# A fused attention and FFN block: the first chunk's q tiles behind its FFN, its attention under the second chunk's tiles, v dense, q loads on two queues

### Which function is being tuned?

```python
xn = layernorm(x)                                   # x: 1 x 16384 x 4096
q = einsum('bse,edh->bsdh', xn, Wq) + bq            # 32 heads, d = 128
k = einsum('bse,edh->bsdh', xn, Wk) + bk            # 8 heads
v = einsum('bse,edh->bsdh', xn, Wv) + bv
k, v = repeat(k, 4, axis=-1), repeat(v, 4, axis=-1)
scores = einsum('bsdh,bseh->bsde', q, k) / sqrt(128)   # per token, 128 x 128
attn = softmax(scores, axis=-1)
attn_out = einsum('bsde,bseh->bsdh', attn, v).reshape(x.shape)
w = unpack4(qweight) * scales + zeros               # 4096 x 4096, two weights in an int32
ffn = xn @ w.T + 2 * (xn @ lora_A.T) @ lora_B.T
out = x + attn_out + ffn
```

### What was edited?

The order of the tiles is other: the first chunk's two q tiles come after its eight FFN tiles, and the second chunk runs K, K, Q, Q, F0, V, V, F1 to F7. The first chunk's attention starts in the second chunk's first K tile (slot 232, before slot 120), the second one's in its second V tile (slot 333, before 312). The 64 query weight loads are summed one per 2.5 slots from slot 32 on, before one per slot from slot 12. v lies with one row of 1024 tokens per head in `vch` (before: nine values per token side by side), so its writes and the memset of the ones are dense and the value matmul reads it with a stride. Of a window's eight q loads four are issued by GpSimd. At the start the q bias is loaded before x, and TensorE no longer waits for the memset of `vch`. The LoRA down projection follows K1 and uses a `g` bank.

```diff
-FPRE = 2
 TILES = ([(0, "K", 0), (0, "K", 1), (0, "V", 0), (0, "V", 1)]
-         + [(0, "F", f) for f in range(FPRE)]
+         + [(0, "F", f) for f in range(8)]
          + [(0, "Q", 0), (0, "Q", 1)]
-         + [(0, "F", f) for f in range(FPRE, 8)]
-         + [(1, "K", 0), (1, "K", 1), (1, "V", 0), (1, "V", 1), (1, "Q", 0), (1, "Q", 1)]
-         + [(1, "F", f) for f in range(8)])
+         + [(1, "K", 0), (1, "K", 1), (1, "Q", 0), (1, "Q", 1), (1, "F", 0),
+            (1, "V", 0), (1, "V", 1)]
+         + [(1, "F", f) for f in range(1, 8)])
...
-SA = [AT[(c, "Q", 1)] * 16 + 8 for c in range(2)]
+SA = [AT[(1, "K", 0)] * 16 + 8, AT[(1, "V", 1)] * 16 + 13]
...
-WQ0 = 12
+WQ_SLOT = [32 + (5 * n) // 2 for n in range(NWQ)]
...
+WQ_SUM = {s: n for n, s in enumerate(WQ_SLOT)}
+WQ_STORE = {s + 1: n for n, s in enumerate(WQ_SLOT)}
+WQ_LOAD = {(WQ_SLOT[n - NWST] + 1 if n >= NWST else WQ_SLOT[0] - 6 + n): n for n in range(NWQ)}
...
-_b = AT[(0, "F", 7)] * 16
+_b = AT[(0, "Q", 1)] * 16
...
-                                    vch[:, tok * 9:tok * 9 + 9],
+                                    vch[:, tok:tok + 8 * CHT + 1:CHT],
...
             pe.wait_ge(init_v, 1)
-            pe.wait_ge(init_p, 1)
...
-                        dst = vch[:, b * 512 * 9:(b + 1) * 512 * 9].rearrange(
-                            "p (t n) -> p t n", n=9)[:, :, g]
+                        dst = vch[:, g * CHT + b * 512:g * CHT + b * 512 + 512]
...
+            def load_window(s):                      # GpSimd
+                at = window(s + 1, 0)
+                if at is None:
+                    return
+                c, w, W = at
+                if w % 8 == 0:
+                    for j, n in enumerate(stg_count(c, w // 8)):
+                        p.wait_ge(d_stg[j], 16 * n)
+                if W == 0:
+                    p.wait_ge(att0, 1)
+                if W >= 4:
+                    p.wait_ge(bdone, 4 * (W - 3))
+                for t in range(4, 8):
+                    dst, src = q_diagonal(W % 4, c * CHT + 16 * w, t)
+                    p.dma_start(out=dst, in_=src).then_inc(d_winp[W % 4], 16)
...
-            p.memset(vch[:, :].rearrange("p (t n) -> p t n", n=9)[:, :, 8], 1.0).then_inc(init_p, 1)
+            p.memset(vch[:, 8 * CHT:9 * CHT], 1.0).then_inc(init_p, 1)
...
-                for t in range(8):                   # SyncE, load_window
+                for t in range(4):
...
                 if l == 8:
-                    e.wait_ge(ogt, 8)
+                    e.wait_ge(wsumd, NWQ)
+                    for j in range(NWSUM):
+                        e.wait_ge(d_wqs[j], 16 * (NWQ // NWSUM))
...
+            e.dma_start(out=bqrow, in_=bqin).then_inc(d_bq, 16)
+            e.dma_start(out=ident[:], in_=ident_in).then_inc(d_set, 16)
+            e.dma_start(out=bv[:], in_=bvin).then_inc(d_set, 16)
             e.dma_start(out=xt[0], in_=xin[0:128, :]).then_inc(d_x[0], 16)
             e.dma_start(out=xt[1], in_=xin[128:256, :]).then_inc(d_x[1], 16)
-            e.dma_start(out=ident[:], in_=ident_in).then_inc(d_set, 16)
-            e.dma_start(out=bv[:], in_=bvin).then_inc(d_set, 16)
-            e.dma_start(out=bqrow, in_=bqin).then_inc(d_bq, 16)
```

More of the change, by code:

```diff
@@ L341, in build_program @@
         d_win = [sem("d_win%d" % i) for i in range(4)]
+        d_winp = [sem("d_winp%d" % i) for i in range(4)]
         d_row = [sem("d_row%d" % i) for i in range(2)]
@@ L363, in xcol, with q_diagonal @@
             return xnT[:, k * CHT + t0: k * CHT + t0 + n]
+        def q_diagonal(b, t0, t):
+            dst = qbd[8 * t:8 * t + 8, b * 2048:(b + 1) * 2048].rearrange(
+                "p (r x) -> p r x", r=2)[:, :, t * 128:(t + 1) * 128]
+            return dst, qd[t0 + t:t0 + 16:8, :].rearrange("r (g d) -> g r d", d=128)
         def window(s, back):
@@ L392, in transposes @@
             def transposes(l, g):
-                if l >= 8 and l % 8 == 0 and g == 0:
-                    pe.wait_ge(rmaxd, 4 * NW)
                 if g == 0:
@@ L414, in scores_a @@
                 if q == 0:
[L415 to L419, removed]
+                    pe.wait_ge(d_win[W % 4], 96 * (W // 4 + 1))
+                    pe.wait_ge(d_winp[W % 4], 64 * (W // 4 + 1))
+                    if W == 0:
+                        pe.wait_ge(att0, 1)
+                        pe.wait_ge(xte_d, 32)
+                        pe.wait_ge(xte_a, 32)
                 Q = 4 * W + q
@@ L443, in scores_b @@
                     pe.wait_ge(expd, Q - 1)
-                if w == 0 and q == 0:
-                    pe.wait_ge(l1ready, 2 * (c + 1))
                 b, r = W % 4, q // 2
@@ L504, in gemm_rows @@
                     pe.wait_ge(gfree, u - 2)
+                if part == 0 and half == 0 and p == 0 and tt - 1 == AT[(c, "K", 1)]:
+                    pe.wait_ge(l1ready, 2 * c + 1 + r % 2)
                 if part == 0 and kind == "K" and idx == 0 and r == 0:
@@ L533, in gemm_v @@
                     pe.wait_ge(gfree, u - 1)
+                if part == 0 and r == 0 and p == 0 and tt - 1 == AT[(c, "K", 1)]:
+                    pe.wait_ge(l1ready, 2 * c + 2)
                 if p == 0 and r % 2 == 0 and part == 0:
@@ L555, in lora_down @@
                 pe.wait_ge(d_aaug, 16)
-                if c:
-                    pe.wait_ge(expd, 4 * NW * c)
+                nxt = 8 * (AT[(c, "K", 1)] + 1)
                 for b in range(2):
                     ins = None
+                    pe.wait_ge(gfree, nxt - 2 + b)
                     for k in range(32):
-                        ins = pe.matmul(b_bank[b][0:17, :], abf[:, k * 17:(k + 1) * 17],
+                        ins = pe.matmul(g_bank[(nxt + b) % 3][0:17, :], abf[:, k * 17:(k + 1) * 17],
                                         xcol(k, b * 512, 512), start=(k == 0), stop=(k == 31))
@@ L603, in pe_program @@
                 lora_up(s)
-                if s < NS and i == 15 and TILES[tt][1:] == ("V", 1):
+                if s < NS and i == 15 and TILES[tt][1:] == ("K", 1):
                     lora_down(TILES[tt][0])
@@ L685, in first_pass @@
                         if c and idx == 0 and m == 0:
-                            v.wait_ge(avdone, NW * c)
+                            v.wait_ge(avdone, NW)
                         if u == AT[(0, "V", 0)] * 8:
                             v.wait_ge(init_p, 1)
-                        dst = vch[:, b * 512 * 9:(b + 1) * 512 * 9].rearrange(
-                            "p (t n) -> p t n", n=9)[:, :, g]
+                        dst = vch[:, g * CHT + b * 512:g * CHT + b * 512 + 512]
                         v.tensor_scalar(dst, bank, bv[:, g:g + 1], None,
@@ L721, in lora_rows @@
                 for c in range(2):
-                    if s == AT[(c, "V", 1)] * 16 + 16:
+                    if s == AT[(c, "K", 1)] * 16 + 16:
+                        nxt = s // 2
                         for b in range(2):
@@ L727, in lora_rows @@
                             v.tensor_scalar(l1[0:17, b * 512:(b + 1) * 512],
-                                            b_bank[b][0:17, :], 2.0, None,
+                                            g_bank[(nxt + b) % 3][0:17, :], 2.0, None,
                                             ALU.mult).then_inc(l1ready, 1)
@@ L749, in xt_rows @@
                     m = l % 8
-                    v.wait_ge(gdone, AT[(0, "F", 7)] * 8 + (m // 2) * 2 + 2)
+                    v.wait_ge(gdone, AT[(0, "Q", 1)] * 8 + (m // 2) * 2 + 2)
                 m = l % 8
@@ L756, in sum_heads @@
             def sum_heads(s):
-                n = s - WQ0
-                if not 0 <= n < NWQ:
+                if s not in WQ_SUM:
                     return
+                n = WQ_SUM[s]
                 o = (n % NWST) * 2048
@@ L792, in dve_program @@
                 first_pass(s)
+                lora_rows(s)
                 copy_row_max(s)
@@ L798, in dve_program @@
                 second_pass(s)
-                lora_rows(s)
-                sum_heads(s)
                 for l, g in TGROUPS.get((s, 1), ()):
@@ L809, in dve_program @@
                         xt_rows(l, g)
+                sum_heads(s)
         def act_program(a):
@@ L864, in xt_rows @@
                 if l >= 8 and g == 1:
-                    a.wait_ge(gdone, AT[(0, "F", 7)] * 8 + (m // 2) * 2 + 2)
+                    a.wait_ge(gdone, AT[(0, "Q", 1)] * 8 + (m // 2) * 2 + 2)
                 dst = xnT[:, :].rearrange("p (k t) -> p k t", t=CHT)[
@@ L951, in partial_heads, with clear_windows @@
                                 wst[:, o + 1536:o + 2048], ALU.add).then_inc(wpart, 1)
[L953 to L959, removed]
+            def load_window(s):
[6 more added lines that the diff above has]
+                        p.wait_ge(d_stg[j], 16 * n)
+                if W == 0:
+                    p.wait_ge(att0, 1)
[4 more added lines that the diff above has]
+                    p.dma_start(out=dst, in_=src).then_inc(d_winp[W % 4], 16)
+            def clear_windows():
+                p.wait_ge(xtp, 64)
```

(34 more changed lines are left out.)

### What does the profiler show before the change?

One profiled execution on the slowest core, in us unless ns is written; L12 is line 12 of the kernel. 1 busy time (PEld: TensorE's weight loads), 2 busy tenths in 40 slices (PEclk: granted clock), 3 DMA queues, 4 the chain that ended last, 5 costly groups with the idle time before them and its releaser, 6 DMA issues.

```text
span 2557.6 us, 39506 instructions; the slowest of 8 cores (2449.5 to 2557.6 us)
## 1 busy us (share of the span) xinstructions
PE 2098.7 (82%) x12800; PEld 1026.6 (40%) x12800; DVE 1151.1 (45%) x1850; ACT 656.2 (26%) x881; POOL 464.9 (18%) x396
## 2 busy tenths in 40 slices
PE   0777478899988888778866799899988888889998
PEld 0433133344444444334323443334544444444443
DVE  2523357531465556545335401221566666653441
ACT  0620001110243434333123400000344434432230
POOL 1013233322001111112331100100001111124333
PEclk9988798999998898888988899999999999989999
DMA  8569989843223333233566644212223333336542
GB/s 169 191 151 298 253 250 312 272 142 133 84 83 98 110 104 117 89 109 121 144 214 201 166 87 79 67 70 83 70 81 116 97 107 93 115 113 185 166 149 78
DMA packets 197368, 355.95 MB, mean 139 GB/s; under 512 B 97458, under 2 KB 116274, under 8 KB 180787
## 3 DMA queue, kind: packets, MB, share of 16 engines
q1 hardware_dynamic: 191396, 319.46, 39.5%
q0 software_dynamic: 5776, 33.98, 8.0%
HBM read 319.64 MB, written 67.11 MB: 151 GB/s over the span
## 4 chain that ended last, share of the span: by engine, by line
PE 39%; SPq 23%; DMA 21%; DVE 6%; issue 6%; ACT 3%; POOL 1%; DVEq 0%; POOLq 0%; ACTq 0%
PE g L519 27%; SPq L1018 12%; DMA att<-wq 8%; DMA out<-xr 6%; SPq L1023 4%; PE g L544 3%; PE g L546 3%; DVE ogs L660 2%; DMA att<-kd 2%; SPq L1032 2%; DMA vch<-bqin 2%; PE b L448 1%; DVE vch L691 1%; PE a L428 1%; DMA deq<-xin 1%
## 5 line engine op out<-in xcount | busy, mean ns | idle before, releaser
L519 PE MATMUL g<-ring,xnT 128*128 128x512 bf16 x6144 | 1511.7, 394 | 48.2 <-DMA ring<-wk 17.3
L519 PEld LDWEIGHTS g<-ring,xnT 128*128 128x128 bf16 x6144 | 597.8, 100 | 730.2 <-issue 138.9
L839 ACT ACTIVATE ring<-deq 128x1024 bf16<-128x1024 int32 x256 | 264.0, 1052 | 1219.1 <-DVE deq L717 1129.6
L618 DVE TENSOR_REDUCE mb<-a 128x4 bf16<-128x512 f32 x512 | 341.6, 679 | 197.9 <-PE a L428 197.0
L941 POOL TENSOR_TENSOR xr<-xr,t 128x512 f32<-128x512 f32 x128 | 166.7, 1302 | 1425.6 <-DVE t L709 1419.8
L823 ACT ACTIVATE att<-b 128x512 bf16<-128x512 f32 x512 | 297.3, 594 | 437.9 <-PE b L448 437.5
L428 PE MATMUL a<-att 65*128 65x128 bf16 x2048 | 212.8, 229 | 108.7 <-DMA att<-kd 107.8
L544 PE MATMUL g<-xnT,ring 128*128 128x512 bf16 x512 | 207.0, 404 | 80.9 <-DVE vch L691 58.0
L428 PEld LDWEIGHTS a<-att 65*128 65x128 bf16 x2048 | 163.2, 103 | 263.2 <-issue 176.7
L448 PE MATMUL b<-att 65*128 65x512 bf16 x512 | 209.6, 409 | 31.5 <-ACT att L823 29.4
L546 PE MATMUL g<-xnT,ring 128*128 128x512 bf16 x512 | 205.9, 402 | 0.0
(11 more groups left out here) (52 smaller groups left out, 966.1 us busy)
## 6 DMA issues: line engine op xcount, KB each, us to landing
att<-wq SPq DMA_DIRECT2D x64, 1024.0 KB, 9.3
deq<-qt SPq DMA_DIRECT2D x128, 512.0 KB, 4.8
out<-xr SPq DMA_DIRECT2D x176, 256.0 KB, 2.5
xr<-xin SPq DMA_DIRECT2D x128, 256.0 KB, 3.4
att<-xin SPq DMA_DIRECT2D x8, 2048.0 KB, 9.9
ring<-wk POOLq DMA_DIRECT2D x16, 1024.0 KB, 19.9
deq<-xin SPq DMA_DIRECT2D x8, 2048.0 KB, 11.1
ring<-wv POOLq DMA_DIRECT2D x16, 1024.0 KB, 18.2
```

Of the source, the lines that this page charges most:

```text
L519: ins = pe.matmul(g_bank[u % 3][:, :], xcol(k, m * 128, 128), ring_at(h, pos), start=(half == 0 and pos == 0), stop=(half == 1 and pos == 15))
L618: v.reduce_max(mb[:, o:o + 4], a_bank[q % 2][:, :].rearrange("p (t e) -> p t e", e=128), axis=AX.X, negate=True).then_inc(rmaxd, 1)
L839: a.activation(ring_at(h, 4 * piece + 2 * low, 2), src, AF.Identity).then_inc(dqc, 1)
```

### What were the times without the change?

| | |
|---|---|
| median of 3 runs | 2560.13 us (2559.28 to 2561.24) |
| the profiled execution's own time | 2559.13 us |
| span of its slowest core, 5 | 2557.6 us (cores: 2449.5 to 2557.6) |
| TensorE matmul busy | 2098.7 us, 82% |
| VectorE, ScalarE, GpSimd busy | 1151.1, 656.2, 464.9 us |
| DMA | 355.95 MB, mean 139 GB/s |
| mean granted TensorE clock, core 5 | 0.928 |
| chain of waits that ended last | TensorE 39%, SyncE's issuing 23%, DMA 21% |

### Faster or slower?

Change in run time: -5.9%.

The changed kernel took 2411.69 us, the kernel before 2560.68 us in the same session: ratio 0.9405, 95% interval 0.9369 to 0.944. The forecast was 2395 us.

What follows compares the result with a forecast made beforehand. TensorE was held by a memset, strided v writes and attention window loads, with SyncE's issuing leading the attention and DMA busy under the weight reads. 2560 - 20 - 60 - 80 - 15 + 10 = 2395 us, range 2310 to 2490.

Steps and rivals of the forecast that it cites:

- The start: Start of the kernel: TensorE no longer waits for the memset but still for the first x tile; 20 of 65.1 us off.
- The stretch with the query weight reads: From 192 to 512 us: dense v and query weights spread over ten tiles take off 60 of 107 us lost.
- the step from there to a slower TensorE: Spread reads stay close to what the DMA engines moved, so only 60 us of the 107 lost are gained.
- the named way to a slower kernel: Whole first FFN stays at 0.322 us a matmul, losing 273 us instead of 107; about 2630 us; slower given 0.08.
- The gains that it kept there: In the slower case, 95 us still gained from start, attention and late work.
- the 64 us that were read as one FFN tile: An undisturbed FFN tile was taken to need 64 us for its 299 matmuls, 0.214 us each.
- The attention: Both attentions: half the q loads move to GpSimd's queue, gaining 80 us, half of TensorE's 166 us idle there.
- 10 us against it for more units finished late: More late FFN units, each with an extra read and write of output rows, and GpSimd's sums plus q loads cost 10 us.
- the old attention's idle time: TensorE idle 95 us in the first and 71 us in the second attention before; half of the 166 was taken as gain.
- Dense v in the second chunk: Second chunk's v, dense and free of attention, gives 15 us more.

### Why was the prediction right, and where its terms were not?

**The main cause.** Two parts of the change made the gain together: the spread of the query weight reads over ten tiles, and the four q loads a window that GpSimd issues in SyncE's place. On core 5 the change saved 164 us, 124 of them outside the attention, and 96 of those in the four tiles K1, V0, V1 and F0 of the first chunk. Before, VectorE summed one of the query weights' 64 loads of 1 MB per slot there and waited 101.2 us for them, with the writes of v and other results that TensorE needs behind the sums in its program. TensorE waited 69 us for VectorE and 28 us for its own weights, and 13 us in all after the change. With the order of the tiles and the spread reads alone, v still strided, these tiles took 269 us instead of 349; dense v gives the rest (253).

But this gain stands only because SyncE was relieved: with the order of the tiles and the spread reads alone the kernel took 1.4% longer than before (ratio 1.0137, 1.0041 to 1.0233), and with everything but the split of the q loads it took the time of before (0.9986, 0.9952 to 1.002). In the latter core 5 was 138 us faster outside the attentions and 119 us slower in them: the new order puts 47 late jobs, each with a load and a store of output rows, beside the 64 windows of the first attention (22 before), and SyncE issues all of it one after the other. Taking four q loads a window off SyncE gave 160 us back in the two attentions. On the old order the same split was worth 3% (0.9696, 0.9613 to 0.978). So neither half accounts for the 6% by itself: the order moves time out of the tiles and into SyncE's list, and the split shortens the list.

The Trainium skill, page "Trainium Kernel Development and Optimization", section "Key Constraints", says that DMAs issued from several engines interleave on the same 16 DMA engines and that this "only saves the sequencer's issue time". The traces agree: the DMA engines were only 0.33 to 0.40 busy in the attentions of either kernel, and what the split saved was SyncE's issue time. In the new order that was the bottleneck, and the saving was worth 0.058 of 2561 us (0.9986 - 0.9405), about 149 us.

**The start, 20 us forecast for no longer waiting for a memset.** Smaller, and for another reason. On core 5 the first K tile ended at 162.5 us instead of 178.0. In the kernels that kept the old start it ended between 168.5 and 176.8 us, in the others with the new one between 161.8 and 163.7, so the start is worth 5 to 16 us. The memset by itself held TensorE for only 0.5 us: before, it ended at 64.9 us and the first normalised x tile at 64.4 (start, length, instruction, idle time before it and what ended it):

```profile
60.19 4.70 POOL L971 MEMSET vch<- 128x1024 bf16 x1 [48.70 <-DMA bqs<-vch]
62.21 2.22 ACT L857 ACTIVATE att<-att,rs 128x2048 bf16<-128x2048 f32 x1
```

Both stood behind the q bias, which was loaded behind two x tiles and added at 49.8 us. VectorE's timeline after shows it there at 10 us; now the first x tile itself is what the statistics wait for:

```profile
10.07 2.28 DVE L787 TENSOR_TENSOR vch<-vch 1x2048 f32<-1x2048 f32 x1
35.70 4.84 DVE L746 BATCH_NORM_STATS2 st<-att 128x6 f32<-128x512 f32 x8 [22.03 <-DMA att<-xin]
```

So by the trace the gain at the start comes from the earlier load of the q bias; no run parts it from the memset.

**The stretch with the query weight reads, 60 us forecast for it with dense v.** The place was right and the size too small: 96 us on core 5. The prediction took 60 of 107 us because the reads, spread over ten tiles, would stay close to the rate that the DMA engines moved. They did (272 GB/s, before 271), but the step from there to a slower TensorE failed: F1 to F7 ran at 0.219 us a matmul with the DMA engines 0.86 busy. For the same reason the named way to a slower kernel, the whole first FFN at 0.322 us a matmul, did not come about. (The gains that it kept there, 20 + 80 - 10, make 90 us and not 95; and the 64 us that were read as one FFN tile hold more than one, which takes 57.0 us, at the same 0.214 us a matmul.) The way to a slower kernel that the runs found, SyncE's longer list, was not among its rivals.

**The attention, 80 us forecast for the split of the q loads, and 10 us against it for more units finished late.** The two belong together: in the two attentions of core 5 the new order cost 119 us, and the split gave 160 us back, so 40 us were left, all but 4 of them in the second attention. The step that failed was to take the old attention's idle time as the starting point. With the split alone in the old order the kernel did gain about 78 us, but the new order's attention has another list. In it a load of output rows into one of four buffers is issued straight after the store that frees this buffer, so SyncE waited 107.0 us for stores in the first attention, 47 times (56.9 us, 32 times before), with the next windows' loads behind it. The 10 us were sized by the rows' extra traffic and GpSimd's additional work; the price of 91 late units instead of 48 lay in SyncE's list. Issuing the load one slot later took the change to 2307.09 us, 105 us less. The wait itself was not new: the same edit took about 93 us off the kernel before (0.9634, 0.9515 to 0.9752).

**Dense v in the second chunk, 15 us.** This cannot be read off alone, since the second attention now begins in the second V tile. With v put back to its old layout in all four V tiles the kernel took 29 to 39 us more, 16 of them in the first chunk's tiles on core 5, which leaves 13 to 23 us for the second chunk. The wait for v of 58.0 us, which the prediction put to strided writes, was only in part theirs: with v strided, but the query weights spread, 39.3 us were left.

The sum, 2395 us, came within 17 us of the 2411.69 measured, and that is luck in part: outside the attention the terms were too small (95 us, on core 5 124), in the attention too kind (70 us, on core 5 40), and the two errors nearly cancelled. That each stretch had its own limit, and that both the tiles and the attention would gain, was right.

### What carries over to other kernels?

When a queue that one engine issues in order feeds the critical path, add up its list per stage, issue times and the waits in between, for the new order of work and not only for the old one: the order alone was slower here until the list was shared. In such a list a load that reuses a buffer should stand well behind the store that frees it; one slot of distance was worth about 100 us after this change and about 93 us before it. Large reads that are wanted late can be spread: at 0.86 of the DMA engines' time they left TensorE alone, while at the same rate they had cost it some 80 us where VectorE waited for each of them, one a slot, with TensorE's results behind it.

### What did the runs show of the hardware that was not expected?

Issuing the same small q load takes SyncE longer on odd cores. Before the change, cores 4 and 5 (instructions, ns min/median/max, first and last start):

```profile
L1018 SPq DMA_DIRECT2D att<-qd x1024: 264/298/1491, 648.5 to 2163.6; - x171
L1018 SPq DMA_DIRECT2D att<-qd x1024: 264/423/1618, 654.9 to 2265.8; - x171
```

The other even cores also have a median of 298 ns and the other odd ones 423. By the medians, eight loads a window and 128 windows make 128 us of it (1024 x 0.125), and the odd cores' spans were 70 to 108 us longer than core 4's (2519.5 to 2557.6 against 2449.5). With four loads on GpSimd the difference between odd and even cores all but disappears (after: 2368.1 to 2398.1 and 2393.2 to 2406.9), and it is back when all eight are on SyncE (2456.8 to 2466.7 and 2536.3 to 2558.5). GpSimd takes longer for one, the same on both kinds of core; after the change, core 5, with the same 557 ns as median on cores 0 and 1:

```profile
L977 POOL DMA_DIRECT2D att<-qd x512: 547/557/1002, 1011.1 to 2144.6; - x171
```

Why odd cores issue more slowly no run here shows.
